# Value products of an attention block issued two units later in a fused two-layer kernel

**Profiler page.** The page is one execution under the profiler, slowest core; times in us unless marked ns, Lnnn a source line. Parts: engine busy times, 40 slices in busy tenths (PEclk is TensorE's granted clock), DMA queues, the critical chain, the costliest instruction groups (busy, mean ns, idle before and its releaser), DMA issues.

```text
span 3056.0 us, 52267 instructions
## 1 busy us (share of the span) xinstructions
PE 2625.1 (86%) x15254; PEld 1518.1 (50%) x15254; DVE 1823.8 (60%) x5752; ACT 1751.2 (57%) x3065; POOL 520.3 (17%) x518
## 2 busy tenths in 40 slices
PE   3998989899898989989898898989889898998963
PEld 1454554545455454555545455454545545464443
DVE  4637665656566556576666656565676556566552
ACT  3647656556565556666565665655576565566620
POOL 0101121211112121121112112111111212111025
PEclk9969989979799797999999798997999799798876
DMA  5000000000000000000000000000000000000002
GB/s 145 1 4 5 1 9 5 9 4 1 12 1 9 4 9 5 1 9 5 9 5 9 5 1 9 4 9 4 9 5 1 9 5 9 4 4 10 1 11 28
DMA packets 52791, 29.65 MB, mean 10 GB/s; under 512 B 16729, under 2 KB 49378, under 8 KB 52450
## 3 DMA queue, kind: packets, MB, share of 16 engines
q1 hardware_dynamic: 45538, 23.38, 2.7%
q0 software_dynamic: 6912, 2.18, 0.6%
HBM read 16.04 MB, written 10.63 MB: 9 GB/s over the span
## 4 chain that ended last, share of the span: by engine, by line
PE 65%; DVE 13%; issue 12%; ACT 5%; POOL 2%; DMA 1%; SPq 1%; ACTq 0%; DVEq 0%; POOLq 0%
PE bank L1225 17%; PE bank L1202 9%; PE bank L1251 8%; PE bank L1239 6%; PE bank L1248 4%; PE bank L1274 3%; PE bank L1262 3%; PE bank L1265 2%; PE bank L1314 2%; DVE lo L904 2%; ACT hi L594 1%; PE bank L1289 1%; ACT QKT L575 1%; DVE hi L901 1%; ACT probs L590 1%
## 5 line engine op out<-in xcount | busy, mean ns | idle before, releaser
L590 ACT ACTIVATE probs<-bank,lift 128x512 f32<-128x512 f32 (+2 forms) x1024 | 655.3, 645 | 370.1 <-PE bank L1251 361.0
L1225 PE MATMUL bank<-w,hidT 128*128 128x128 f32 x4608 | 714.2, 298 | 32.8 <-DVE acc L893 30.1
L1225 PEld LDWEIGHTS bank<-w,hidT 128*128 128x128 f32 x4608 | 601.8, 200 | 173.6 <-issue 106.7
L904 DVE TENSOR_TENSOR lo<-probs,hi 128x512 f16<-128x512 f32 (+2 forms) x768 | 477.4, 622 | 173.1 <-ACT hi L594 156.1
L502 POOL TENSOR_TENSOR lo<-probs,hi 128x512 f16<-128x512 f32 (+2 forms) x256 | 264.8, 1034 | 1522.2 <-ACT hi L594 1522.2
L565 ACT ACTIVATE hidT<-bank,b 128x512 f32<-128x512 f32 x576 | 370.1, 695 | 253.0 <-PE bank L1202 252.2
L594 ACT ACTIVATE hi<-bank,lift 128x512 f16<-128x512 f32 (+2 forms) x752 | 471.1, 626 | 0.0
L1251 PE MATMUL bank<-QKT 32*128 32x512 f16 (+2 forms) x1024 | 397.0, 403 | 20.8 <-ACT hi L594 20.8
L893 DVE SCALAR_TENSOR_TENSOR acc<-bank,cw,acc 128x128 f32<-128x128 f32 x512 | 173.1, 348 | 272.5 <-PE bank L1225 200.7
L1239 PE MATMUL bank<-masks,ident 128*128 128x512 f16 x752 | 283.9, 431 | 39.1 <-ACT QKT L575 39.1
L1251 PEld LDWEIGHTS bank<-QKT 32*128 32x128 f16 x1024 | 91.5, 92 | 323.9 <-issue 265.3
(11 more groups left out here) (209 smaller groups left out, 3140.9 us busy)
## 6 DMA issues: line engine op xcount, KB each, us to landing
x<-x_dram SPq DMA_DIRECT2D x17, 256.0 KB, 2.9
xn_d<-xn SPq DMA_DIRECT2D x16, 256.0 KB, 2.3
out_dram<-out_sb SPq DMA_DIRECT2D x16, 256.0 KB, 2.3
hidT<-in_L_ffn_w_dram SPq DMA_DIRECT2D x1, 2048.0 KB
slot_d<-entry,slot POOLq DMA_INDIRECT x128
w_a<-in_L_ffn_W_dram SPq DMA_DIRECT2D x1, 1024.0 KB, 9.8
w_b<-in_L_ffn_V_dram SPq DMA_DIRECT2D x1, 1024.0 KB, 8.9
out_dram<-zero_rows_dram SPq DMA_DIRECT2D x1, 1024.0 KB, 10.9
```

The costliest lines, as they stand in the source:

```text
L590: ins = nc.scalar.activation(probs[:, i % 4, 0:n], b[:, 0:n], ACT.Exp, bias=lift[:, 0:1], scale=ATT_SCALE)
L904: lows.inc(nc.vector.tensor_tensor(lo16[:, wide, 0:n], probs[:, slot, 0:n], hi16[:, wide, 0:n], ALU.subtract))
L1225: ins = nc.tensor.matmul(y, hidT[:, n % 3, c, t * P:(t + 1) * P], w2[:, e, c, :], start=(c == 0), stop=(c == HC - 1 and e != E))
```

**Timings so far.**

| | before |
|---|---|
| median of 3 runs, lowest, highest | 3097.2 us, 3054.9 us, 3106.05 us |
| profiled execution, its own time | 3058.03 us |
| its span | 3056.0 us |
| TensorE busy | 2625.1 us (86%) |
| VectorE busy | 1823.8 us (60%) |
| ScalarE busy | 1751.2 us (57%) |
| GpSimd busy | 520.3 us (17%) |
| mean granted clock of TensorE | 0.884 |
| chain that ended last | PE 65%, DVE 13%, issue 12%, ACT 5% |

**Computes.**

```python
x = L0_attn_hidden
xn = _layernorm(x, axis=-1)
x = x + _L0_attn_ref(xn, ...) + _L0_ffn_ref(xn, ...)
xn = _layernorm(x, axis=-1)
x = x + _L1_attn_ref(xn, ...) + _L1_ffn_ref(xn, ...)

# in _L0_attn_ref, with the masks "i >= j" (global) and "0 <= i - j < 32" (local)
scores = jnp.einsum('bhqd,bhkd->bhqk', q, k) / np.sqrt(HD).astype(np.float32)
scores = jnp.where(mask, scores, jnp.float32(-1e+30))
probs = jax.nn.softmax(scores, axis=-1)
return jnp.einsum('bhqk,bhkd->bhqd', probs, v)
```

**Change tried.** In the global stage the value products of a key block move from the iteration of its last unit (g = 3, behind the scores two units ahead of that) to the second iteration of the next key block (g = 1), behind the scores four units ahead of the block's last; those of the last key block follow the loop. The local stage does the same; there the sum over the groups moves from g = 2 to g = 3 of the next block, the division on VectorE from g = 3 to g = 0 of the block after, and the turn and the copy behind it by one unit each. In the global stage sum, division, turn and copy stay at their units, as does ScalarE's copy to `oparts` in both stages.

```diff
@@ VectorE, local stage
-                        if b and g == 3:
-                            divide(b - 1, LOCAL[b - 1][1])
-                        if b >= 2 and g == 1:
+                        if b >= 2 and g == 0:
+                            divide(b - 2, LOCAL[b - 2][1])
+                        if b >= 2 and g == 2:
                             oT_copy(*LOCAL[b - 2][0:2])
...
+                    divide(len(LOCAL) - 2, LOCAL[-2][1])
                     oT_copy(*LOCAL[-2][0:2])
@@ TensorE, global stage
+                    def values_g(i):
+                        qt, _, kt = U[i]
+                        if kt == 0 and qt >= 2:
+                            pe.wait_ge(oparts_sb.sem, oparts_sb.at(s, qt - 1))
+                        values_products(i, i % (2 * KVH), P, kt, qt, kt == 0, kt == qt)
...
-                        if g == KVH - 1:
-                            if kt == 0 and qt >= 2:
-                                pe.wait_ge(oparts_sb.sem, oparts_sb.at(s, qt - 1))
-                            values_products(i - 3, (i - 3) % (2 * KVH), P, kt, qt, kt == 0, kt == qt)
+                        if g == 1 and i > 1:
+                            values_g(i - KVH - 1)
...
+                    values_g(len(U) - KVH)
                     while ypsum.n < 12:
@@ TensorE, local stage
+                    def values_l(b):
+                        pe.wait_ge(oparts_sb.sem, oparts_sb.at(s, T + b - 1))
+                        values_products(len(GLOBAL_UNITS) + KVH * b, KVH * b % (2 * KVH), LOCAL[b][1], b, b, True, True)
...
-                        if g == KVH - 1:
-
-                            pe.wait_ge(oparts_sb.sem, oparts_sb.at(s, T + b - 1))
-                            values_products(len(GLOBAL_UNITS) + i - 3, (i - 3) % (2 * KVH), nq, b, b, True, True)
-                        if b and g == 2:
+                        if g == 1 and b:
+                            values_l(b - 1)
+                        if b and g == 3:
                             sum_parts(b - 1, LOCAL[b - 1][1])
-                        if b >= 2 and g == 0:
+                        if b >= 2 and g == 1:
                             turn_out(b - 2, *LOCAL[b - 2][0:2])
...
+                    values_l(len(LOCAL) - 1)
                     while ypsum.n < 24:
```

More of the change, by code:

```diff
@@ L1429, in body @@
                             keep_warm(2)
-                        q0, nq, k0 = LOCAL[b]
-                        if g == KVH - 1:
-                            pe.wait_ge(oparts_sb.sem, oparts_sb.at(s, T + b - 1))
-                            values_products(len(GLOBAL_UNITS) + i - 3, (i - 3) % (2 * KVH), nq, b, b, True, True)
-                        if b and g == 2:
+                        if g == 1 and b:
+                            values_l(b - 1)
+                        if b and g == 3:
                             sum_parts(b - 1, LOCAL[b - 1][1])
-                        if b >= 2 and g == 0:
+                        if b >= 2 and g == 1:
                             turn_out(b - 2, *LOCAL[b - 2][0:2])
```

**Outcome.** Change in run time: +7.7%.

The changed kernel took 3313.0 us (median of 4 runs, 3293.65 to 3332.66), the kernel before 3087.4 us beside it: ratio 1.0769, 95% interval 1.0641 to 1.0897. Ratios and intervals are formed from the runs within 1.5% of their kernel's fastest, so they can differ from the quotient of the two medians. The forecast was 3050 us, 2980 to 3112 us.

The account below looks back on a forecast made before the run. TensorE, ScalarE and VectorE were said to take turns in the global stage, TensorE in program order. From 3097.2 us, 47 us gained less 19 us gave 28 us net; with 20 us from the clock, 3050 us (2980 to 3112).

Parts of the forecast that it names:

- The wait for the low parts goes: Global attention stage: TensorE's 61.9 us wait at the low-part value products, 2.44 us of it at one sequence's first key block.
- the first block's wait: Global stage, first key block: two scores, one warming product and gate-weight turns fill about 2.2 us per sequence, 35 us over 16.
- Its 1.06 us for the turns: Global stage, first key block: time claimed for the four turns of the gate weights within the filled 2.2 us.
- The later copy: Global stage: copy of block sums starts two units later, its reading products stay; 0.4 us in three places, 16 sequences, 19 us lost.
- Fewer empty stretches: Granted clock, which falls at the global stage's long wait: fewer empty stretches may shorten this, 20 us gained on average.
- The other side: Rival, no separate chance given: clock falls anyway, late sums stop ScalarE a good 1 us in each of three places; 3130 us.

**Why the prediction was wrong.**

The main cause of the measured outcome: ScalarE's copy of a finished block's sums kept its place in ScalarE's program while the products that it reads moved two units later. ScalarE executes its program in order, so it stood in front of the copy with exponentials at hand: 417.1 us of waiting in 160 copies instead of 101.1 us. With the copy moved later and the products left late, the time came back to 0.990 of before (0.978 to 1.002), though in the global stage the sum and what follows it moved too, and 96 warming products of 41 us at most were dropped; with the copy moved earlier in the kernel before and no product moved, the wait was 584.6 us and the time at least 1.165 of before.

How that became 245 us of span: TensorE's idle time grew by only 22.7 us, but its busy time by 222.0 us for the same 15254 products, with the mean clock at 0.821 instead of 0.884. The lower clock follows the place of the copy in both attention stages. Summed over 16 sequences, the time at the lower clock was 410 us in the global and 77 us in the local stages of the kernel before, 576 and 261 us in the changed kernel, 284 and 78 us with the copy moved later, and 802 and 556 us with the copy alone moved earlier in the kernel before.

The path from the copy to the clock is shown in part. In a local stage at full clock TensorE's waits grew from 0.2 to 3.2 us, all for accumulations on VectorE, which itself waits for late exponentials. One more warming product (a product that nobody reads) in three of four local units of the changed kernel cut the time at the lower clock there from 261 to 82 us, with the copy's wait left at 378.4 us; that speaks for too little work on TensorE as the reason there. For the global stage that link is only argued. And over the span VectorE's wait for the exponentials (156.1 us before, 336.0 us changed) and TensorE's wait for the accumulations (30.1 and 67.0 us) stayed at 282.9 and 60.5 us when the copy was moved later and the loss was gone. Which single gaps make the clock fall stays open.

Point by point:

- *The wait for the low parts goes.* Right: 61.9 us became 6.1 us.
- *Scores, a warming product and the turns of the gate weights fill the first block's wait, 2.2 us a sequence, 35 us.* Wrong: the turns come next in the program and wait for VectorE themselves, 1.34 us where the wait had been 2.44 us (20.7 us in 16 sequences), and the two scores are behind them. Only some 1.1 us of 2.44 us was there to gain. The prediction filled the gap with work without asking on what that work waits. Its 1.06 us for the turns was also misread, from a row that the end of its window cut at four instructions; in full the row of the kernel before has eight, and 1.91 us.
- *The later copy costs 0.4 us in three places of 16 sequences, 19 us.* This is the step that failed. As TensorE's wait for the copied sums the size was right (30.6 us instead of 12.6 us, 18.0 us more). But the copy was counted only by whom it makes wait, not by what it makes wait behind it: ScalarE stood 316 us longer. And it was counted for the global stage only; in the local stage, where TensorE's sum had been moved along, ScalarE's copy had not. There the wait in five copies of a sequence rose from 15 to 243 us, and the local half of the change alone cost 6.1%.
- *Fewer empty stretches may shorten the lower clock, 20 us.* Wrong in sign: the time at the lower clock over the span went from about 709 to about 1182 us.
- *The other side: late sums stop ScalarE as well, a good 1 us in each of three places, 3130 us.* The right mechanism at the wrong size: in its three places ScalarE stood about 1.5 us longer each (103 us instead of 33 us in 48 copies), but five more copies of a sequence, those of the local stage, stand in front of further exponentials, with stands of up to 2.79 us at full clock; and the rival had no price for the lower clock, which had most of the loss: the global half alone cost 4.1%.

**What to carry to other kernels.**

When an engine's work is issued later, go through every other engine's program for the instructions that wait for it, and move them too (here two units in the global and one in the local stage brought the time back): on an engine that executes in order, a wait that comes too early holds up everything behind it. Here that was worse than the wait that was removed, 316 us more on ScalarE against 55.8 us less on TensorE. Price such a stand by what is behind it (here the exponentials that feed both other engines), not by the length of the waiting instruction. A clock that falls can make the loss many times TensorE's own new idle time: here 22.7 us of it went with 244.7 us of span, as the same products ran longer at the lower clock.

**What the runs showed of the hardware that was not expected.**

The clock also falls without any long stand of TensorE. In the changed kernel's local stage of 39.58 us, its longest idle time ahead of the fall was 0.99 us, and the windows around it read:

```profile
1550.00:1553.00 3.00, 2.26 (x19) 1.27 (x18) 1.50 (x6) 0.48 (x2) 0.00 (x0) 1.00 0.00 0
1553.00:1556.00 3.00, 3.00 (x23) 2.05 (x20) 0.85 (x3) 2.72 (x7) 0.91 (x1) 1.00 0.01 3
1556.00:1559.00 3.00, 2.01 (x16) 1.58 (x16) 1.99 (x8) 2.03 (x5) 0.00 (x0) 0.91 0.00 0
1559.00:1562.00 3.00, 3.00 (x18) 1.60 (x16) 1.13 (x4) 0.00 (x0) 0.00 (x0) 0.50 0.02 5
```

TensorE's busy time is 2.01 of 3.00 us where the fall begins and 3.00 us once the clock is at 0.50, so a full busy share does not show that the clock is high. And the fall is not the same each time: in the same execution the same stage kept the full clock in another sequence and took 33.08 us instead of 39.58 us.
